# A decoder layer on one core: the last stage as two loops, over 19 padded and 16 full tiles

## The edit

The last stage becomes two loops. The first (`x_slot`) makes the second part of the 19 sorted tiles, and scatters each tile's rows without padding into a new buffer in DRAM, `x2_rows`, at the row's place among the 2048 sorted rows (`cpos`). The second (`f_slot`) loads them as 16 full tiles and makes the third part. Sorted tiles are loaded into four row buffers; rows to be scattered have two, and so have the rows loaded back. Sigmoid and square now come from ScalarE, with one product on VectorE in place of two. ScalarE's copy of a tile's rows goes; the token number and the place of each row are copied as single columns. TensorE loads the tile's expert number twice per tile, where it was once.

```diff
+    x2_rows = nc.dram_tensor("x2_rows", [NTOK, D + 1], F32).ap()
+    x2_v = x2_rows.rearrange("(t p) r -> t p r", p=P)
+    sorted_4 = sorted_rows[0:SORTED // 4 * 4 * P, :].rearrange("(t q p) r -> t q p r", p=P, q=4)
+    x2_2 = x2_rows.rearrange("(t q p) r -> t q p r", p=P, q=2)
...
-        gu, x2, silu, hid = rope[:, 0, 0, 0, :], rope[:, 0, 0, 1, :], rope[:, 0, 1, 0, :], rope[:, 0, 1, 1, :]
+        gu, sq, silu, hid = rope[:, 0, 0, 0, :], rope[:, 0, 0, 1, :], rope[:, 0, 1, 0, :], rope[:, 0, 1, 1, :]
+        x1_ring = [rows[:, k, 0:D + 2] for k in range(4)]
+        vv_flat = vv[:].rearrange("p a t d -> p (a t d)")
+        x2_out = [vv_flat[:, k * (D + 1):(k + 1) * (D + 1)] for k in range(2)]
+        obuf = vv_flat[:, 2 * (D + 1):2 * (D + 1) + D]
         probsB_flat = probsB[:].rearrange("p h s -> p (h s)")
-        x1_in = probsB_flat[:, 0:ROW]
...
-            sp.dma_start(sorted_rows.rearrange("(t p) r -> p t r", p=P)[:, :, D:D + 1],
-                         cst[:, C_PAD:C_PAD + SLOTS].rearrange("p (t o) -> p t o", o=1),
-                         allow_slow_non_contiguous=True).then_inc(pads_stored, 16)
+            for c in range(2):
+                sp.dma_start(sorted_rows.rearrange("(t p) r -> p t r", p=P)[:, :, D + c:D + c + 1],
+                             cst[:, C_PAD:C_PAD + SLOTS].rearrange("p (t o) -> p t o", o=1),
+                             allow_slow_non_contiguous=True).then_inc(pads_stored, 16)
...
+            def load_x1(t):
+
+                i, k = number(t, 4), place_in(t, 4)
+                if later(i - 3):
+                    hold(sp, sp_passed, x1_free, i - 3)
+                src = sorted_v[i, :, 0:D + 2] if isinstance(i, int) else sorted_4[bass.ds(t[0], 1), t[1], :, 0:D + 2].rearrange("o p r -> (o p) r")
+                sp.dma_start(x1_ring[k], src).then_inc(x1_loaded[k], 16)
+
+            def load_x2(t):
+
+                j, k = number(t, 2), place_in(t, 2)
+                if later(j - 1):
+                    hold(sp, sp_passed, e_read, j - 1)
+                hold(sp, sp_passed, x2_scattered, 16 * (j + E))
+                src = x2_v[j, :, :] if isinstance(j, int) else x2_2[bass.ds(t[0], 1), t[1], :, :].rearrange("o p r -> (o p) r")
+                sp.dma_start(x2_ring[k], src).then_inc(x2_loaded[k], 16)
...
+
+            for i in range(4):
+                load_x1((0, i))
+            with sp.Fori(1, SORTED // 4) as r:
+                for m in range(4):
+                    load_x1((r, m))
+            for i in range(SORTED - 3, SORTED):
+                load_x1((0, i))
+            for j in range(2):
+                load_x2((0, j))
+            with sp.Fori(1, NTILE // 2) as r:
+                for m in range(2):
+                    load_x2((r, m))
+            sp.wait_ge(out_stored, 16 * NTILE)
 
 
...
+            def x1_transposes(t):
+                i, k = number(t, 4), place_in(t, 4)
+                pe.wait_ge(x1_loaded[k], 16 * turn(t, 4) + 16)
+                if later(i):
+                    pe.wait_ge(xt_read, i)
+                for k4 in range(KT):
+                    mm = pe.transpose(ringB[0][:, k4 * P:(k4 + 1) * P], x1_ring[k][:, k4 * P:(k4 + 1) * P], ident)
+                mm.then_inc(xt_done, 1)
+
+            def gu_transposes(t):
+                i = number(t, 4)
+                pe.wait_ge(gu_done, i + 1)
+                if later(i):
+                    pe.wait_ge(gt_read, i)
+                for k in range(KT):
+                    mm = pe.transpose(ringB[1][:, k * P:(k + 1) * P], gu[:, k * P:(k + 1) * P], ident)
+                mm.then_inc(gt_done, 1)
+
+            def z_part(t):
+                i = number(t, 4)
+                e = expert_of(t)
+                pe.wait_ge(xt_read, i + 1)
+                if later(i):
+                    pe.wait_ge(z_read, i)
                 times(z_bank[:], x1T_hi, x1T_lo, selected(e)).then_inc(z_done, 1)
 
-            def y_part(i, e, n):
-                pe.wait_ge(t_read, n + 1)
-                if not isinstance(i, int):
+            def y_part(t):
+                i = number(t, 4)
+                e = expert_of(t)
+                pe.wait_ge(gt_read, i + 1)
+                if later(i):
                     pe.wait_ge(y_read, i)
                 times(y_bank[:], guT_hi, guT_lo, selected(e)).then_inc(y_done, 1)
...
+            def x2_transposes(t):
+                j, k = number(t, 2), place_in(t, 2)
+                pe.wait_ge(x2_loaded[k], 16 * turn(t, 2) + 16)
+                pe.wait_ge(xt_read, SORTED + j)
+                for k4 in range(KT):
+                    mm = pe.transpose(ringB[0][:, k4 * P:(k4 + 1) * P], x2_ring[k][:, k4 * P:(k4 + 1) * P], ident)
+                mm.then_inc(xt_done, 1)
+
+            def hid_transposes(t):
+                j = number(t, 2)
+                pe.wait_ge(relu_done, j + 1)
+                pe.wait_ge(gt_read, SORTED + j)
+                for k in range(KT):
+                    mm = pe.transpose(ringB[1][:, k * P:(k + 1) * P], hid[:, k * P:(k + 1) * P], ident)
+                mm.then_inc(gt_done, 1)
+
+            def u_part(t):
+                j = number(t, 2)
+                pe.wait_ge(xt_read, SORTED + j + 1)
+                if later(j):
+                    pe.wait_ge(relu_done, j)
                 times(u_bank[:], x2T_hi, x2T_lo, lambda k: (up_hi[:, k, :], up_lo[:, k, :])).then_inc(u_done, 1)
...
+            def x_slot(r, m):
+                z_part((r, m))
+                x1_transposes((r, m + 1))
+                y_part((r, m - 1))
+                gu_transposes((r, m))
+
+            def f_slot(r, m):
+                e_part((r, m), 0)
+                hid_transposes((r, m))
+                e_part((r, m), 1)
+                x2_transposes((r, m + 1))
+                d_part((r, m))
+                u_part((r, m + 1))
 
             pe.wait_ge(a_read, DVE_LOOP + DVE_BATCH * (NB - 1) + 2 + (E + 1) * KT + TT)
...
+            x1_transposes((0, 0))
+            z_part((0, 0))
+            x1_transposes((0, 1))
+            gu_transposes((0, 0))
+            with pe.Fori(0, SORTED // 4) as r:
+                for m in range(1, 5):
+                    x_slot(r, m)
+            x_slot(0, SORTED - 2)
+            z_part((0, SORTED - 1))
+            x2_transposes((0, 0))
+            y_part((0, SORTED - 2))
+            gu_transposes((0, SORTED - 1))
+            u_part((0, 0))
+            y_part((0, SORTED - 1))
+            f_slot(0, 0)
+            with pe.Fori(0, NTILE // 2 - 1) as r:
+                for m in range(1, 3):
+                    f_slot(r, m)
+            last = (0, NTILE - 1)
+            e_part(last, 0)
+            hid_transposes(last)
+            e_part(last, 1)
+            d_part(last)
 
...
+            def z_out(t):
+
+                i = number(t, 4)
                 act.wait_ge(z_done, i + 1)
+                if later(i):
+                    act.wait_ge(gu_done, i)
                 act.activation(silu, ringA[0][:], ACT.Sigmoid).then_inc(sig_done, 1)
...
+            def x_slot(r, m):
+                z_out((r, m))
+                x_tile_hi(number((r, m), 4) + 1, x1T_hi)
+                g_tile_hi(number((r, m), 4), guT_hi)
+
+            def f_slot(r, m):
+                n = SORTED + number((r, m), 2)
+                tile_relu((r, m))
+                g_tile_hi(n, hT_hi)
+                tile_gate((r, m))
+                x_tile_hi(n + 1, x2T_hi)
+
...
+            def x2_out_rows(t):
+
+                i, k = number(t, 4), place_in(t, 2)
+                if later(i):
+                    pool.wait_ge(x2_scattered, 16 * i)
+                hold(pool, pool_passed, x2_ready, i + 1)
+                pool.indirect_dma_start(x2_rows, bass.IndirectOffsetOnAxis(ap=place_ring[:, k:k + 1], axis=0), x2_out[k], None,
+                                        bounds_check=NTOK - 1, oob_is_err=False).then_inc(x2_scattered, 16)
...
+            second_root((0, 0))
+            with pool.Fori(0, SORTED // 4) as r:
+                for m in range(4):
+                    x2_out_rows((r, m))
+                    second_root((r, m + 1))
+            for i in range(SORTED - 3, SORTED - 1):
+                x2_out_rows((0, i))
+                second_root((0, i + 1))
+            x2_out_rows((0, SORTED - 1))
+            with pool.Fori(0, NTILE // 2) as r:
+                for m in range(2):
+                    third_root((r, m))
+                    store((r, m))
 
...
             def normalize_rows(b):
                 dve.tensor_copy(rows[:, :, D], cst[:, bass.ds(C_ID + b * TT, TT)])
+                dve.tensor_copy(rows[:, :, D + 1], cpos[:, bass.ds(b * TT, TT)])
...
+
+                link(dve.memset(first_c, 0.0))
+                for e in range(1, E):
+                    link(dve.tensor_tensor(first_c[:, e:e + 1], first_c[:, e - 1:e], total[:, e - 1:e], ALU.add))
+                link(dve.tensor_tensor(base, first_c, earlier, ALU.add))
+                for e in range(E):
```

(233 more changed lines are left out.)

170 lines of the change are left out of this document (22 added, 148 removed).

## What the kernel has to compute

```python
x = layernorm(x + attention(x))                      # 16 heads, causal, rotary
# second part: expert e of a token = min(id // 6250, 3); g and u use the same matrix
g = silu(x @ ctx[e].T); u = x @ ctx[e].T; y = (g * u) @ ctx[e].T
x = layernorm(x + y)
# third part
shared = relu(x @ W_up.T) @ W_down.T
rw = softmax(top_k(x @ W_gate.T, 2))                 # 8 gates
x = layernorm(x + shared + sum(rw) * (x @ W_expert))
```

## Where the time went without the edit

| | |
|---|---|
| median of 3 runs | 808.42 us (807.34 to 810.74) |
| profiled execution, its own time | 810.1 us |
| its span | 808.1 us |
| TensorE matmul busy | 726.1 us, 90% |
| VectorE busy | 507.7 us, 63% |
| ScalarE busy | 301.2 us, 37% |
| GpSimd busy | 221.8 us, 27% |

### Profiler output for the unedited kernel

The page is one execution under the profiler, slowest core; times in us unless marked ns, Lnnn a source line. Parts: engine busy times, 40 slices in busy tenths (PEclk is TensorE's granted clock), DMA queues, the critical chain, the costliest instruction groups (busy, mean ns, idle before and its releaser), DMA issues.

```text
span 808.1 us, 14421 instructions
## 1 busy us (share of the span) xinstructions
PE 726.1 (90%) x4404; PEld 557.4 (69%) x4405; DVE 507.7 (63%) x1349; ACT 301.2 (37%) x599; POOL 221.8 (27%) x280
## 2 busy tenths in 40 slices
PE   4769989999999999999988746999999999999994
PEld 3646656677666776656654534888888888888883
DVE  3777886666866677566776542466566666656663
ACT  3514455525545246443466411222222222222220
POOL 0504333326333362343422240011111111111111
PEclk9959999999999999999999986999999999999999
DMA  8568453304543044420457110101010110110100
GB/s 244 154 183 222 118 132 79 80 0 132 152 108 78 0 131 128 133 57 21 131 134 254 56 66 13 27 24 38 15 37 26 39 39 26 39 39 26 38 27 3
DMA packets 41332, 65.69 MB, mean 81 GB/s; under 512 B 11207, under 2 KB 13255, under 8 KB 41296
## 3 DMA queue, kind: packets, MB, share of 16 engines
q1 hardware_dynamic: 36768, 56.85, 26.4%
q0 software_dynamic: 2800, 8.43, 2.8%
q10 hardware_dynamic: 1728, 0.01, 0.1%
HBM read 26.43 MB, written 14.46 MB: 51 GB/s over the span
## 4 chain that ended last, share of the span: by engine, by line
PE 74%; DVE 9%; issue 6%; POOL 4%; ACT 3%; DMA 3%; SPq 0%; POOLq 0%; DVEq 0%; ACTq 0%
PE A L459 12%; PE A L460 11%; PE A L461 11%; PE B L678 4%; PE num L564 4%; PE B L529 4%; PE C L551 4%; PE den L564 3%; PE num L459 2%; PE num L461 2%; PE num L460 2%; POOL rope L932 2%; PE C L461 2%; PE C L459 2%; PE C L460 2%
## 5 line engine op out<-in xcount | busy, mean ns | idle before, releaser
L459 PE MATMUL A<-arena 128*128 128x512 f32 (+2 forms) x472 | 179.6, 380 | 7.8 <-DVE arena L1301 2.9
L460 PE MATMUL A<-arena 128*128 128x512 f32 (+2 forms) x472 | 173.8, 368 | 0.0
L461 PE MATMUL A<-arena 128*128 128x512 f32 (+2 forms) x472 | 173.6, 368 | 0.0
L1077 DVE CUSTOM_DVE_ANT_0 B<-B,cst 128x128 f32<-128x128 f32 (+3 forms) x256 | 122.8, 509 | 79.4 <-PE B L529 74.8
L459 PEld LDWEIGHTS A<-arena 128*128 128x128 f32 x472 | 91.7, 194 | 28.3 <-issue 7.5
L1301 DVE TENSOR_TENSOR arena<-B,arena 128x512 fp32r<-128x512 f32 x77 | 53.0, 688 | 80.0 <-ACT arena L882 80.0
L796 ACT ACTIVATE probsA<-C 128x512 f32<-128x512 f32 (+1 forms) x128 | 62.6, 494 | 105.0 <-PE C L551 104.4
L461 PEld LDWEIGHTS A<-arena 128*128 128x128 f32 x472 | 90.9, 193 | 14.8
L460 PEld LDWEIGHTS A<-arena 128*128 128x128 f32 x472 | 91.6, 194 | 12.3
L551 PE MATMUL C<-arena 128*128 128x256 f32 (+2 forms) x256 | 91.0, 364 | 5.9 <-ACT probsB L796 3.0
L529 PE MATMUL B<-arena 96*128 96x256 f32 (+2 forms) x256 | 82.0, 365 | 14.9 <-DVE mx L1077 9.7
(11 more groups left out here) (154 smaller groups left out, 1321.7 us busy)
## 6 DMA issues: line engine op xcount, KB each, us to landing
arena<-rope SPq DMA_DIRECT2D x192, 128.0 KB, 2.5
probsB<-sorted_rows SPq DMA_DIRECT2D x20, 256.5 KB, 2.6
sorted_rows<-ybuf SPq DMA_DIRECT2D x20, 256.0 KB, 4.0
x_in<-in_x_dram SPq DMA_DIRECT2D x4, 1024.0 KB, 6.6
rows<-in_x_dram SPq DMA_DIRECT2D x4, 1024.0 KB, 7.4
x_in<-in_ctx_dram SPq DMA_DIRECT2D x2, 1024.0 KB, 8.0
rope<-in_ctx_dram SPq DMA_DIRECT2D x2, 1024.0 KB, 8.3
probsA<-in_L_attn_w_qkv_dram SPq DMA_DIRECT2D x2, 768.0 KB, 8.1
```

The costliest lines, as they stand in the source:

```text
L459: pe.matmul(o, l_hi, r_hi, start=first, stop=False)
L460: pe.matmul(o, l_hi, r_lo, start=False, stop=False)
L461: return pe.matmul(o, l_lo, r_hi, start=False, stop=last)
L1077: a = dve.tensor_tensor_reduce(scores, scores, mask[:, S - w:S], 1.0, -3.0e38, ALU.add, ALU.max, mx[:, qt, h:h + 1])
```

## Expected

The prediction took TensorE to bound the last stage. It took off 28 us for three tiles' feed-forward work and 3 us at the head, and added 3 us for additions, giving 780 us, range 773 to 790.

## Measured

The kernel now needs 3.7% less time.

The changed kernel takes 777.58 us (median of 4 runs, 775.68 to 782.27), against 807.96 us before (median of four runs, one more than in the table above): a ratio of 0.963, 95% interval 0.958 to 0.968, or 30.4 us less. The profiled execution of the changed kernel took 775.68 us, the fastest of its four, and that of the kernel before took 810.1 us, near the slow end of its four. So the two traces, set side by side, flatter the change by about 4 us, 2 us from each.

What follows compares the result with a forecast made beforehand.

Steps and rivals of the forecast that it cites:

- main term: Last stage: feed-forward work of three padded tiles goes, 9.3 us each, 28 us saved.
- Two small terms: Head of the last stage: 3 us saved; added sort operations, padding column, drain and expert register loads: 3 us lost.
- TensorE as the only bound of the stage: Last stage: TensorE busy 100.00 of 100 us, so only removed TensorE work shortens it if shorter turns hide the rest.
- the scatter that a tile waits for: First loop's short turns: each tile waits for its scatter, which they might not hide; part of the 815 us case.
- split of VectorE's work: New loops: VectorE's 9.7 us per old turn becomes about 4.5 of 6.3 and 5.1 of 9.3 us, so should hide.
- The head: Start of the last stage: TensorE's 3.2 us wait for the first normalized tile goes, 3 us saved.
- The additions: About a dozen small sort operations, second padding column, drain between loops, two expert register loads per tile: 3 us lost together.
- The strongest way to the other side: Short turns fail to hide round trip or scatter; 35 turns lose about 1 us each, 815 us; slower by over 0.5%: 0.04.

## Looking back

### Why the prediction was right

The prediction gave 780 us and a range of 773 to 790 us; the kernel took 777.58 us, 30.4 us less than before. Its main term was sized right. Two small terms were too small by 5 and by 3 us, with opposite signs. That they nearly cancelled was luck; the main term was not.

- **The main cause is the feed-forward work of the three padded tiles, which is no longer done.** The prediction took u, d, the two expert halves and eight transposes of a tile from the old timeline as 9.3 us, times three 28 us. The turns of the new second loop take 9.23 us, 27.7 us for three. With the second loop put back to 19 tiles, and all else as changed, the kernel took 805.88 us: 28.3 us of the 30.4.
- **TensorE as the only bound of the stage** was right for the kernel as it stands. It is busy for 102.34 of 102.34 us in the first loop and 110.00 of 110.00 in the second, at full clock, and the short turns of 6.41 us hide the round trip over ScalarE and VectorE. The prediction said that the slack would be little, and named the scatter that a tile waits for as a danger, but its argument went by round trips and busy time. The number of buffers was not part of it, and it decides: with three row buffers instead of four the kernel took 840.23 us, with one buffer for the scattered rows instead of two 805.21 us. Its split of VectorE's work was near: 4.5 us of a short turn and 5.1 us of a long one were forecast, and 63.01 / 102.34 x 6.41 = 3.9 us and 59.19 / 110 x 9.23 = 5.0 us were measured.
- **The head was sized too small.** The prediction took off 3 us for the wait of TensorE for the first normalized tile (3.2 us). The new form with the same tiles and the same sort is worth 8.0 us: the kernel before with the added sort operations took 813.92 us, the changed kernel over 19 tiles 805.88 us. The trace of the kernel before and that of the changed one put 5.8 us in the head (21.08 us before, 15.30 us after) and 1.6 us in the first turn behind it, which before still ran in part at the low clock. In four more traces with the changed kernel's head it took 13.4 us three times, as the clock rose sooner, and 15.5 us once, so 5.8 us is the lower end. The step that failed is counting a single wait: TensorE was idle for 8.25 us of the old head and is for 3.50 us of the new, 4.75 us less, and the longer head ran at no higher clock (0.66 on average, against 0.65). What each smaller part of the new form is worth, such as the rows loaded ahead or one product less on VectorE, was not measured by itself.
- **The additions were sized too small.** The prediction gave 3 us for the sort, the padding column, the drain between the loops and the second load of the expert's number together. The sort operations and the column alone cost 5.8 us: put into the kernel before, they took it from 808.12 to 813.92 us. The 2.5 us of operations lie where TensorE waits for VectorE, TensorE stands 1.99 us there, and its clock is at half for some 7 us. The drain between the loops shows one wait, of 0.93 us, and inside the turns TensorE shows none that the loads of the expert's number would explain, as it is busy throughout.
- **The strongest way to the other side**, 35 turns that lose about 1 us each, for 815 us, did not happen; with one buffer less for the scattered rows the first loop loses about 1.2 us in each of its later turns and 5.4 us at its end, and nearly the whole gain is gone. The prediction named that danger, but its 1 us per turn was a guess and not worked out from the time that a scatter takes.

The account in medians: 28.3 us less for three tiles, 8.0 us less for the new form, 5.8 us more for the sort and its column, 30.5 us less in all. That this meets the 30.4 us measured is no proof of the parts: each is the difference to the next of four kernels, so the sum comes out by itself, but for the 0.2 us by which the median of the kernel before moved. The parts are good to one or two microseconds. Read from single traces, the new form gives 324.3 - 315.3 = 9.0 us and the three tiles 315.3 - 289.2 = 26.0 us of the last stage, where the trace with 19 tiles has a head of 13.4 us and that with 16 one of 15.3 us. Ahead of the last stage they differ as well: with the same instructions it begins at 484.56 us in the trace with 16 tiles and at 489.13 us in that with 19. So the medians are used.

### What to carry to other kernels

Where an engine is busy all the time in a stage, work that is taken out there is worth its own length, and a round trip through memory that lets padding be dropped costs next to nothing if it is hidden (here one wait of 0.93 us for TensorE between the loops). Whether it is hidden is a matter of order, not of busy shares: for each buffer, add the time from the last reader to the landed transfer, and set it against the moment at which the next user stands in its engine's order of work. When a loop's turns become shorter (here 6.4 us instead of 15.6), do this sum again for every buffer in it.

A few microseconds of small operations ahead of a wait of TensorE, and the waits of a head, cost more than their length here, as the clock was low behind them; price such terms by the traces' stretches at the low clock, not by the wait alone.

### What the runs showed that was not expected

- Clock: a wait of 1.99 us for TensorE, with one of 0.20 us behind it, was followed by some 7 us at half clock in the middle of a busy stretch, and 2.5 us of added work cost 5.8 us.
- Scatters: in the changed kernel a scatter of 128 rows of 513 numbers started 0.9 us after its rows were ready and landed 3.9 us after its issue (median of 14), where the stores of the kernel before, 128 rows of 512 numbers by the same kind of scatter, landed after 2.8 us. The changed kernel's own stores to the output, in its second loop, land after 2.8 us too. Why those of the first loop take longer was not tested; more loads run beside them (the DMA engines' share is 0.27 there, 0.18 in the second loop). With a single buffer, VectorE's next column copy comes 5.0 us behind the scaled rows, and the turn is 7.6 us instead of 6.4.
- Both buffer counts sit at the edge: one row buffer less costs 62.7 us, one scatter buffer less 27.6 us, both 76.0 us, less than their sum of 90.3 us. The traces fit the reading that turns made longer by one leave room for the other: VectorE waits for the scatter 18 times and 54.5 us with one scatter buffer alone, and 6 times and 7.0 us with both taken away.
